# A state-space layer with routed experts: norm statistics, the first spread, the second half's B rows and the tail rearranged

## The edit

The statistics of all four sequences are taken before the first scan, and their scale and shift for sequences 1 to 3 in one piece. Pair 0's u is spread by a matmul with a selection matrix and a copy by ScalarE instead of by DMA, and VectorE takes both of its products; pair 0's place in the row of transfers falls away. `b_ps` is filled for sequences 1 to 3 by a transfer of 256 KB and a copy by ScalarE, no longer by a matmul. The last sequence's experts come in twos from its third pair on, and its second half's C rows are copied into `b_ps` instead of projected. The tail's second weight tile no longer has the group norm's shift in it: the mean is taken off the rows on VectorE, and the product of gn_b with silu(z) is added earlier. Pieces of ScalarE's, GpSimd's and SyncE's lists change place; the sum of the shared weights goes from VectorE to GpSimd; dummy matmuls are of 256 columns instead of 512, twice as many, and more of them stand in the head and the tail. In the diff, renamed semaphores (`db_pool` to `db_first`, `db_dve` to `db_second`), declarations and some moved pieces are left out.

```diff
 def expert_pairs(b, p):
     first = b * NP
-    if b < B - 1 or p < NQ:
-        return [first + p - 1] if first + p else []
-    return {4: [first + 3, first + 4], 5: [first + 5], 6: [first + 6, first + 7], 7: []}[p]
+    if b == 0:
+        return {0: [], 1: [], 2: [0], 3: [1], 4: [2], 5: [3, 4], 6: [5], 7: [6]}[p]
+    if b < B - 1 or p < 2:
+        return [first + p - 1]
+    return [first + 2 * p - 3 + k for k in range(2) if 2 * p - 3 + k < NP]
...
+                eng.wait_ge(S["b1_rdy"], n - 1) if n > 1 else eng.wait_ge(S["wx_rdy"], 1)
+                eng.dma_start(b1_row, bc[n, PS:DS, :].unsqueeze(0).to_broadcast([PC, PS, L])).then_inc(S["b1_in"], 16)
...
+            for P in range(RING):
+                spread_dt(P)
+            for P in range(1, RING):
+                spread_u(P)
+            gates_to_dram(0)
+            spread_dt(RING)
+            spread_u(RING)
+            for G in range(GR):
+                spread_gates(G)
             for P in range(PAIRS):
                 b, p = divmod(P, NP)
                 if p == 4 and b < B - 1:
                     rows_to_dram(b + 1)
-                if P + RING < PAIRS:
+                if 0 < P < PAIRS - RING:
                     spread_dt(P + RING)
                     spread_u(P + RING)
                 if p == 4 and b < B - 1:
                     spread_rows(b + 1)
                 if p == 6 and b < B - 1:
                     gates_to_dram(b + 1)
-                elif P > 0 and P + GR - 1 < PAIRS:
-                    if p == 7:
-                        spread_gates(P + GR - 2)
-                    spread_gates(P + GR - 1)
+                if p == 7 and b < B - 1:
+                    for G in expert_pairs(b, 6):
+                        spread_gates(G + GR)
+                if p != 6 or b == B - 1:
+                    for G in expert_pairs(b, p):
+                        if G + GR < PAIRS:
+                            spread_gates(G + GR)
+                if P == 3:
+                    eng.dma_start(wout[:, :], w_out).then_inc(S["wout_in"], 16)
...
+            def first_products():
+                dve.wait_ge(S["u0_rdy"], 1)
+                dve.wait_ge(S["b_row_rdy"], 1)
+                inc(dve.tensor_tensor(db[:, 0, 0, :], u_sp[:, 0, :], b_row[:, 0:L], ALU.mult), "db_first")
+                dve.wait_ge(S["pe_b1"], 1)
+                inc(dve.tensor_tensor(db[:, 0, 1, :], u_sp[:, 0, :], b_ps[:, :], ALU.mult), "db_second")
...
+                if b == B - 1:
+                    inc(dve.tensor_copy(gc[:, :], y_ps[:, 0:1]), "gn_mean_rdy")
...
-                    if b == 0:
-                        if p in (1, 3):
-                            ln_stats({1: 2, 3: 3}[p])
-                        if p in (2, 4):
-                            shifts({2: 2, 4: 3}[p])
...
             ln_stats(1)
+            ln_stats(2)
             dve.wait_ge(S["sp_pos"], 1)
             dve.wait_ge(S["sp_ln"], 1)
             inc(dve.tensor_tensor(dtv[:, 0:L], spp[:, :], sp[:, :], ALU.add), "dtv_rdy")
+            ln_stats(3)
             biased_scores(0)
             score_max(0)
...
-            for piece in (exp_sum, sum_inverse, top_eight, top_two, without_top_two):
-                piece(0)
-            input_product(0)
-            shifts(1)
+            exp_sum(0)
+            sum_inverse(0)
+            shifts(1, B - 1)
+            top_eight(0)
+            top_two(0)
+            without_top_two(0)
+            first_products()
...
-            for piece in (s_sum, y_sum, channel_stats, channel_mean_var, group_mean, norm_shift):
-                piece(b)
-            dve.wait_ge(S["gn_c"], b + 1)
-            inc(dve.tensor_scalar(wgc[:, :], wout[:, O_Y:O_Y + D], gc[:, :], None, ALU.mult), "wgc_rdy")
+            s_sum(b)
+            y_sum(b)
+            channel_stats(b)
+            channel_mean_var(b)
+            group_mean(b)
+            dve.wait_ge(S["gn_mean_rdy"], 1)
+            dve.wait_ge(S["zs_rdy"], B)
+            dve.wait_ge(S["pe_out"], b)
+            inc(dve.scalar_tensor_tensor(yn[:, :], yv[:, :], gc[:, :], zs[:, slot(b)], ALU.subtract, ALU.mult), "yz_rdy")
...
+            def first_u():
+                act.wait_ge(S["pe_u0"], 1)
+                go("u0_rdy", u_sp[:, 0, :], s_ps[:, :], ACT.Copy)
+            def second_half_b(n):
+                act.wait_ge(S["b1_in"], 16 * n)
+                act.wait_ge(S["db_second"], n * NP)
+                go("b1_rdy", b_ps[:, :], b1_row, ACT.Copy)
+            def last_c():
+                act.wait_ge(S["db_second"], PAIRS)
+                go("c_last_rdy", b_ps[:, :], c_row[:, (B - 1) % 2, 1, :], ACT.Copy)
+            def last_weights():
+                act.wait_ge(S["wout_in"], 16)
+                go("wgg_rdy", wgg, wout[:, O_Y:O_Y + D], ACT.Identity, scale=v(V_GG))
+                go("wgb_rdy", wgb, wout[:, O_Y:O_Y + D], ACT.Identity, scale=v(V_GB))
...
+                    if p == 0 and before and after:
+                        ln2(n)
+                    if p == 1:
+                        if before:
+                            experts_sigmoid(b - 1)
+                        else:
+                            state_log(0)
+                            state_sigmoid(0)
                     if p == 3 and after:
                         softplus_sides(n)
-                        softplus_log(n)
...
                     if p == 5:
-                        if before:
-                            gn_apply(b - 1)
                         z_out(b)
                     if p == 6 and after:
                         state_log(n)
-                        state_sigmoid(n)
+                        gates_out(n)
...
-                    if b == 0 and p in (2, 4):
-                        ln_rstd({2: 2, 4: 3}[p])
                     if p == 0:
                         if after:
                             xn_out(n)
-                            ln2(n)
+                            if not before:
+                                ln2(n)
                         if before:
                             xn_to_psum(b)
+                            f_out(b - 1)
+                            experts_exp(b - 1)
                     if p == 1 and after:
                         h_out(n)
                     if p == 2 and after:
                         conv_out(n)
                         conv_log(n)
                         conv_sigmoid(n)
+                    if p == 3 and after:
+                        softplus_log(n)
+                    if p == 4 and before:
+                        gn_apply(b - 1)
                     if p == 5:
                         z_sigmoid(b)
-                    if p == 6 and after:
-                        gates_out(n)
-                    if p == 7 and not after:
-                        f_out(b)
-                        experts_sigmoid(b)
+                        if not after:
+                            last_weights()
+                    if p == 6:
+                        if after:
+                            state_sigmoid(n)
+                            second_half_b(n)
+                        else:
+                            last_c()
+                            f_out(b)
+                            experts_exp(b)
+                            experts_sigmoid(b)
...
             first_rows()
+            ln_rstd(1, B - 1)
             decay(0)
+            first_u()
             first_c()
             gates_out(0)
-            ln_rstd(1)
+            ln1(1)
             state_exp(0)
-            state_log(0)
-            state_sigmoid(0)
-            ln1(1)
             for b in range(B):
                 sequence(b, b > 0, b < B - 1)
-            gn_factors(B - 1)
-            act.wait_ge(S["gn_a"], B)
-            go("wga_rdy", wga[:, :], wout[:, O_Y:O_Y + D], ACT.Identity, scale=ga[:, :])
+            gn_rstd(B - 1)
+            act.wait_ge(S["wgg_rdy"], 1)
+            go("wga_rdy", wga, wgg, ACT.Identity, scale=gr[:, :])
...
+            tt("wsum_a", wsum[:, :], ws[:, 0, :], ws[:, 1, :], ALU.add)
+            pool.wait_ge(S["half_set"], 1)
+            pool.wait_ge(S["wsum_a"], 1)
+            tt("wsum_b", wsum[:, :], wsum[:, :], half_t, ALU.mult)
+            pool.wait_ge(S["wsum_b"], 1)
+            tt("wsum_rdy", wsum[:, :], wsum[:, :], ident, ALU.add)
...
-                    if p == 7:
+                    if p == 6:
...
-                        if G == PAIRS - 2:
-                            pe.wait_ge(S["db_dve"], PAIRS)
-                            project(b, rest_of(W_C + D), "pe_clast", b_ps)
...
-                    if p == 6 and after:
-                        pe.wait_ge(S["db_dve"], n * NP)
-                        project(n, rest_of(W_B + D), "pe_b1", b_ps)
-                    if p == 7 and not after:
-                        first_of_last_sums()
...
+            pe.wait_ge(S["rt_sc"], 1)
+            pe.wait_ge(S["uv_rdy"], 1)
+            pe.matmul(s_ps[:, :], sel_u, uv[:, 0:L], start=True, stop=True).then_inc(S["pe_u0"], 1)
```

(88 more changed lines are left out.)

97 lines of the change are left out of this document (47 added, 50 removed).

## What the kernel has to compute

```python
xn = layernorm(x)
# state-space branch, on xn
h = layer_norm(xn) * ln_g + ln_b
x, z, dt_raw, res, Bm, Cm, sg = split(h @ in_proj_w.T)   # 4 times 128, then 3 times 16
xc = silu(causal_conv(x, conv_w) + conv_b);  dt = softplus(dt_raw);  A = -exp(A_log)
for t in range(512):                                      # state: 128 channels x 16
    state = exp(dt[t] * A) * state + dt[t] * Bm[t] * xc[t]
    y[t] = sum(state * Cm[t], axis=-1)
    s[t] = mean(state * sigmoid(sg[t]), axis=channels)
y = group_norm(y + xc * D, groups=8) * silu(z)
branch = concat([y, s]) @ out_proj_w.T + res + xn
# expert branch, on xn: the 2 best of 16 experts by softmax, and 2 shared ones
g = silu(xn + sum_e gate_e * (xn @ Wr[e].T + br[e]) + mean(xn @ Ws.T + bs))
out = x + branch * g
```

## Where the time went without the edit

| | us |
|---|---|
| median of 3 runs | 206.88 (206.51 to 208.62) |
| the profiled execution | 205.62, span 203.6 |
| PE busy | 169.4 (83% of the span) |
| DVE busy | 165.2 (81%) |
| POOL busy | 153.7 (75%) |
| ACT busy | 121.5 (60%) |
| first scan starts, last scan starts | 22.94 and 183.03 |

### Profiler output for the unedited kernel

One profiled execution on the slowest core, in us unless ns is written; L12 is line 12 of the kernel. 1 busy time (PEld: TensorE's weight loads), 2 busy tenths in 40 slices (PEclk: granted clock), 3 DMA queues, 4 the chain that ended last, 5 costly groups with the idle time before them and its releaser, 6 DMA issues. The chain is left out here.

```text
span 203.6 us, 2468 instructions
## 1 busy us (share of the span) xinstructions
PE 169.4 (83%) x626; PEld 67.2 (33%) x626; DVE 165.2 (81%) x265; ACT 121.5 (60%) x231; POOL 153.7 (75%) x112
## 2 busy tenths in 40 slices
PE   7995459994769899979799999797988648999962
PEld 2452044431122434422334344233322223343331
DVE  3545759999999979999979799999798999595153
ACT  3776693875296786868928877786164243543220
POOL 1001774899699977899999999999799999477270
PEclk9999556999999999999999999999999997999999
DMA  5969679983999899729997999799969998101001
GB/s 143 270 249 235 161 281 303 301 262 88 245 256 225 201 316 292 212 56 239 257 245 188 287 239 255 233 239 251 247 123 324 279 297 268 66 0 55 0 0 52
DMA packets 20045, 41.94 MB, mean 206 GB/s; under 512 B 2320, under 2 KB 5152, under 8 KB 19904
## 3 DMA queue, kind: packets, MB, share of 16 engines
q1 hardware_dynamic: 20032, 41.79, 75.8%
HBM read 23.63 MB, written 1.38 MB: 123 GB/s over the span
## 5 line engine op out<-in xcount | busy, mean ns | idle before, releaser
L400 DVE TENSOR_TENSOR_SCAN hs<-da_ps,db 128x1024 f32<-128x1024 f32 x32 | 73.2, 2287 | 8.9 <-ACT da_ps L564 7.9
L1049 PE MATMUL f_ps<-xg,wr 128*128 128x512 f32 x128 | 64.1, 625 | 19.6 <-DVE xg L411 19.6
L837 POOL TENSOR_TENSOR hc<-hs,c_row 128x1024 f32<-128x1024 f32 (+1 forms) x32 | 74.6, 2332 | 5.9 <-DVE hs L400 5.7
L564 ACT ACTIVATE da_ps<-dt_sp,a_neg 128x512 f32<-128x512 f32 x64 | 41.4, 678 | 34.2 <-DVE hs L400 33.8
L837 POOL TENSOR_TENSOR db<-u_sp,b_row 128x512 f32<-128x512 f32 x32 | 40.8, 1276 | 7.9 <-DMA u_sp<-uv 7.9
L1049 PEld LDWEIGHTS f_ps<-xg,wr 128*128 128x128 f32 x128 | 23.0, 193 | 56.0 <-DVE xg L411 33.2
L411 DVE TENSOR_TENSOR xg<-g_bc,xn_ps 128x1024 f32<-128x1024 f32 x32 | 38.2, 1199 | 1.1 <-DMA g_bc<-gates 1.0
L388 DVE TENSOR_TENSOR db<-u_sp,b_ps 128x512 f32<-128x512 f32 x32 | 21.8, 681 | 4.8 <-DMA u_sp<-uv 2.2
L1065 PE MATMUL s_ps<-hs,cst 128*32 128x512 f32 x128 | 17.0, 605 | 0.0
L1074 PE MATMUL y_ps<-hc,cst 128*32 128x512 f32 x124 | 15.3, 594 | 0.0
L1018 PE MATMUL s_ps<-hpad,wx 128*128 128x512 f32 x24 | 11.1, 605 | 0.5 <-ACT hpad L564 0.5
(11 more groups left out here) (163 smaller groups left out, 240.7 us busy)
## 6 DMA issues: line engine op xcount, KB each, us to landing
g_bc<-gates SPq DMA_DIRECT2D x32, 512.0 KB, 6.6
dt_sp<-dtv SPq DMA_DIRECT2D x32, 256.0 KB, 7.5
u_sp<-uv SPq DMA_DIRECT2D x32, 256.0 KB, 7.8
c_row<-bc SPq DMA_DIRECT2D x6, 256.0 KB, 4.7
x_tok<-in_x SPq DMA_DIRECT2D x4, 256.0 KB, 6.1
wr<-in_w_r SPq DMA_DIRECT2D x1, 1024.0 KB, 8.6
x_ch<-in_xT SPq DMA_DIRECT2D x4, 256.0 KB, 6.4
b_row<-bc SPq DMA_DIRECT2D x3, 256.0 KB, 3.8
```

The costliest lines, as they stand in the source:

```text
L400: inc(dve.tensor_tensor_scan(flat(hs[:, P % RING, :, :]), da_ps[:, :], flat(db[:, P % DBR, :, :]), 0.0, ALU.mult, ALU.add), "scan_done")
L564: act.activation(dst, src, func, **kw).then_inc(S[name], 1)
L837: pool.tensor_tensor(dst, a, b, op).then_inc(S[name], 1)
L1049: mm = pe.matmul(f_ps[:, :], wr[:, e, :], xg[:, G % XG, k, :], start=False, stop=(e == E - 1))
```

## Expected

VectorE was taken to set sequence 0's pace, with near-full transfers in sequences 1 and 2 and TensorE's queue delaying the last sums. 3.5 + 2.5 + 0 + 3 + 1.3 = 10.3 us off 206.88 gave 196.6 us, range 191.5 to 202.

## On the chip

Change in run time: -4.0%.

| | before | after |
|---|---|---|
| first call, median (lowest to highest) | 207.19 (206.51 to 208.62) | 199.70 (197.82 to 203.25) |
| ratio, 95% interval | | 0.960 (0.950 to 0.970) |
| the same kernels in a later call, median | 205.19 | 201.65 (201.18 to 203.55) |
| ratio, 95% interval | | 0.978 (0.969 to 0.987) |
| profiled execution, first call | 205.62, span 203.6 | 197.82, span 196.0 |

The account below looks back on a forecast made before the run.

Parts of the forecast that it names:

- Head, 3.5 us: Before the first scans: first u by matmul about 2 us sooner, moved sigmoid brings second scan forward; 3.5 us for both.
- Sequence 0, statistics, 2.5 us: Sequence 0, VectorE setting the pace: two statistics rounds moved to the head bring about 4 us, counted 2.5 for DMA share.
- Sequences 1 and 2, zero: Middle sequences: a projection leaves TensorE, 256 KB of transfers and a ScalarE copy come per sequence; nothing much faster, zero.
- The feared lateness of the B rows: Sequence changes: late B rows make ScalarE hold back exponentials 4 us at each of three; 209 us; slower by over 1%: 0.03.
- Last sequence, 3 us: Behind the last scan: earlier experts and one projection less shorten TensorE's queue; at most 4 us, counted 3.
- Tail, 1.3 us: Behind the last sums: two of four last pairs of matmuls and two small factors leave the path, 1.3 us.

## Review

### Why the prediction came out as it did

The forecast was 196.6 us with a range of 191.5 to 202; measured were 199.7 and, in a later call, 201.65 us. The sum was built of five terms, and their sizes were off in both directions.

- **Main cause.** The gain hangs on the earlier start of the scans. With the first u brought by transfer again and the rest of the change in place, the kernel took 204.16 us and its ratio to the kernel before was 1.000; three kernels timed beside it that left out another part (the dummies around the sg projection, the early statistics, the experts in twos) took 200.0 to 201.0 us, at ratios of 0.982 to 0.988. In the two traces of the changed kernel (one execution of each of two calls, 7.6 and 3.9 us ahead at the end) 6.5 and 3.2 us of that stand at the first scan of the last sequence. From there to the end only 1.1 and 0.7 us are added: 3.70 us are gained behind the start of the last scan (20.57 us from there to the end before, 16.87 after), and 2.6 and 3.0 us are lost ahead of it.
- **Head, 3.5 us.** The second scan starts 3.8 and 3.5 us sooner: the size was right. What failed is the step that a lead from the first u and the moved sigmoid reaches the later scans by itself. Those two alone, in the kernel before, gave 204.78 us (205.19 for the kernel before beside it), ratio 1.009 (1.002 to 1.016); the whole head without the new order of transfers gave 202.92 us (205.36), ratio 1.002 (0.996 to 1.008). What the prediction missed is that the fifth pair's u stood behind 512 KB gate transfers, weights and x tiles: GpSimd waited 3.59 us for it before, 6.06 us with the head sped up, and ScalarE read the next sequence's convolution at 38.3 and 38.6 us all the same; in the changed kernel at 33.4 us, or 36.3 with TensorE at half its clock. That the new order of transfers is what lets the lead through is read from these waits; no kernel had the new order without the rest of the change.
- **Sequence 0, statistics, 2.5 us.** This term failed. The lead does grow, from 3.8 us at the second scan to 8.9 at the sixth (3.5 to 6.6 in the second trace), but is 4.3 us at the ninth (1.6): 0.5 us gained, or 1.9 us lost. Ahead of the eighth scan VectorE waits 3.33 us (3.71) for gates that were issued behind the next sequence's dt, u, B and C rows. With this one transfer issued 6.6 us sooner that wait was gone. With the statistics back between the scans, the sixth scan was 2.3 us later than in the first trace and the ninth 0.45, and the kernel took 200.57 us. The prediction took 1.5 us off for the transfers' busy share of 0.88, but didn't ask which transfer would be waited for first once VectorE ran ahead.
- **Sequences 1 and 2, zero.** The lead grew by 2.2 and 1.6 us from the ninth scan to the twenty-fifth. Before, VectorE had to wait for TensorE's projection into `b_ps` at the change of sequence, in the timeline of VectorE of the kernel before:

```profile
144.65 0.69 DVE L388 TENSOR_TENSOR db<-u_sp,b_ps 128x512 f32<-128x512 f32 x1 [1.21 <-PE b_ps L997]
```

  After, the scans 24 and 25 stand 4.58 us apart instead of 6.06, with no such wait, and 16 and 17 stand 5.48 and 5.01 us apart instead of 6.06. In the four kernels that kept the projection the latter is 6.05 or 6.06 us in every trace, in the seven traces with transferred B rows 4.58 to 5.48 us. That these rows do it is read from the traces, not tried alone. The gain isn't sure to last: from scan 24 to 25 other kernels with transferred B rows took up to 7.21 us, where VectorE waited for gates instead. So the projection was worth more than its busy time: it stood ahead of a product that VectorE needs. The feared lateness of the B rows didn't occur: in both traces ScalarE copied them without waiting for their transfer.
- **Last sequence, 3 us.** The mechanism was right: with the experts earlier TensorE's queue behind the last scan is shorter. Its price was missing. With the experts' old schedule the stretch from the last scan to the sum of y was 11.67 us instead of 7.91, but scans 25 to 32 took 37.02 us instead of 39.78, and the kernel took 200.02 us, no more than the changed one. The twos put two of VectorE's products of gates and xn into stretches where it has no idle time, 2.4 us in all, and the time freed ahead of the last scan turns into a wait for TensorE (2.51 us instead of 0.26). TensorE also runs dry there, and at 152 to 156 us its granted clock is 0.50: eight expert matmuls take 5.48 us, and 3.70 us further on at the full clock. That is not the main price: in two other kernels with the twos the clock is 1.00 in these 4 us, and scans 25 to 32 take 38.95 and 39.25 us. Against the kernel before, the stretch from the 26th to the 27th scan also grows by 2.0 us, as VectorE waits 2.93 us instead of 0.98 for gates; with the old schedule that wait is 2.49 us, so it isn't the twos' doing, and its cause stays open. Net against the kernel before: 2.26 us gained between the last scan and the sum of y, 2.6 to 3.0 lost ahead of it.
- **Tail, 1.3 us.** Measured 1.44 us: from the sum of y to the end 10.40 us before, 8.96 after. Right.

So 3.8 + 0.5 + 2.2 - 2.6 + 2.3 + 1.4 makes the 7.6 us of the first trace, and 3.5 - 1.9 + 1.6 - 3.0 + 2.3 + 1.4 the 3.9 us of the second, where 3.5 + 2.5 + 0 + 3 + 1.3 was forecast. The direction was right. That the time is inside the range is in good part luck: terms missed on both sides, and where 10.3 us were forecast, 4.0 us lie between the medians over all executions of the two kernels (205.36 and 201.35 us).

### What to carry to other kernels

Where one queue carries all transfers, look in the trace at what stands ahead of the transfer that the critical engines need next: an earlier start did not bring the next sequence's convolution forward while the fifth pair's rows stood behind bulky transfers. When work is moved off a saturated engine, ask which wait ends last once it is gone; here the wait for one gates transfer took back nearly all of it in one trace and more than all in the other. And pulling work forward to shorten a queue at the end is to be priced where it lands, not only where it leaves. Last, where executions of one kernel spread over 6 us, compare traces near the median, not the fastest.

### What the runs showed of the hardware

- With equal programs, two executions of the changed kernel differed by 3.0 us at the fifth scan: the granted clock was 1.00 at 28 to 32 us in one and 0.50, the 1.2 GHz level, in the other, after TensorE had idled in pieces of 0.5 to 1 us between short bursts in both. The convolution took 3.70 and 5.07 us. The Trainium skill, "TensorE: Matmul & The Clock Gate", section "What's actually happening", calls the length of a slow stretch at a kernel's start "run-variable"; these two traces show the same of a fall 28 us into the kernel.
- Rows of pairs issued behind bulky transfers land behind them: issued at 28.88 us, the fifth pair's u was usable at 36.5 us; issued at 22.48, by 30.7. Moving one gates transfer up 6.6 us in the queue took its wait of 3.33 us away. The Trainium skill, "DMA: Bandwidth & Descriptors", section "Queues, rings and completion order", says that on each DMA engine descriptors are consumed in ring order; these waits fit that.
